# A mixture-of-experts stage: row transfers sent out for two tiles behind one holding operation, and results laid out so that each partition reads 64 tokens in a row

## The chip, the cores and the metric

The kernel runs on one core of a Trainium2 chip. The metric is device time in microseconds of one execution. The kernel before was timed in three runs. One further execution was profiled, and its trace is what is read below. Engine names: PE is TensorE, PEld its weight load, DVE is VectorE, ACT is ScalarE, POOL is GpSimd, SP is SyncE, which here only issues DMAs.

## The reference

The reference is a two-layer decoder block on x of shape 128 x 64 x 128 (8192 tokens of 128 floats): six sublayers, each added to the residual stream after a layer norm. They are a rotary self-attention, a cross-attention, a gated feed-forward, a relative-position attention, a second cross-attention, and a mixture of eight experts with two choices per token. The change is in the last of them, whose reference is

```python
logits = xt @ Wr + br
pr, idx = jax.lax.top_k(logits, 2)
w = jax.nn.softmax(pr, axis=-1)
onehot = jax.nn.one_hot(idx, W1.shape[0], dtype=x.dtype)
cw = jnp.einsum('tk,tke->te', w, onehot)
y = jnp.zeros_like(xt)
for e in range(W1.shape[0]):
    h = jax.nn.silu(xt @ W1[e] + b1[e]) * (xt @ W2[e] + b2[e])
    y = y + (h @ W3[e] + b3[e]) * cw[:, e:e + 1]
```

## The kernel before

The tokens stand in 64 tiles of 128 tokens, one token per partition, and stay in `x_sb` for the whole kernel. Each engine has a program of its own that goes through the sublayers a, b, c, d, e and m in turn; inside a sublayer, `pipeline` runs its stages over the tiles with fixed lags, and semaphores order the engines. All float32, except for masks and counts.

The mixture, m, has three parts that follow each other.

**Routing.** DVE normalizes the tiles into `x_all`, PE transposes them and computes the router's logits, and DVE picks two experts per token and computes for each of the two choices a row of the buffer `sorted_rows` in HBM (`place`), in batches of `BATCH = 8` tiles. ACT, in `row_out`, copies each tile twice into a slot of `rows_out` (`SLOTS = 4` slots, each with a row of 132 floats per choice) and adds the row's destination (`dest_sb`) as its 129th word. POOL, in `spread_out`, waits for the batch's places and the tile's two copies, executes a small operation named `hold` (a 128 x 1 multiplication that carries these waits and counts itself in `held_out`), and then issues two indirect DMAs, one per choice, that scatter 128 rows of 528 B each to `sorted_rows`. `row_out` for a tile waits until the DMAs of the tile four before it have landed. Between batches POOL also computes the reciprocal roots for a later batch (`powers`). Behind its last `row_out`, ACT computes an exponential of the second scores (L787), and behind that DVE works out which expert each of the 136 sorted tiles belongs to (L888 to L916, the semaphore `assigned`). SP waits for all scatters to land and then for `assigned`, and starts to load the sorted tiles.

**Experts.** 136 sorted tiles run through PE (`row_xpose`, `up`, `down`), ACT and DVE; in `spread_y` POOL scatters each tile's 128 results to `y_tok` in HBM by the destination that travelled with the row. The destination of choice c of token p of tile t is row c * 8192 + t * 128 + p, 512 B each. Rows that only pad a tile go to a separate area behind.

**Combining.** For each of 16 groups of four tiles SP loads the results of both choices (256 KB each) into `y_back` (`BACK = 4` slots), DVE adds them, weighted, to `x_sb` (`combine`, eight operations per group, L961), and SP stores the group's output (256 KB). SP's order of work in this part is

```python
for n in range(tiles // SLOTS + 2):
    if n < tiles // SLOTS:
        at_least(sp, s["mixed"], SLOTS * (n - BACK + 1))
        # two loads of group n
    if n >= 2:
        m = n - 2
        sp.wait_ge(s["mixed"], SLOTS * (m + 1))
        # one store of group m
```

so that, since SP works in order, the loads of group n are issued behind the store of group n - 3.

The buffers of the mixture are views of one array `arena` of 14 * 1024 floats per partition; `spare` gives the offset of each user.

Of the kernel before, what the change touches and what calls it, by code (L numbers as in the profile page):

```python
# [32 lines left out]
P = 128  # L33
# [14 lines left out]
HK = H * S  # L48
HALF = HK // 2
# [9 lines left out]
TOP = 2  # L59
# [4 lines left out]
SLOTS = 4  # L64
RW = P + 4
BACK = 4
BATCH = 8
# [9 lines left out]
def at_least(eng, sem, value):  # L77

    if not isinstance(value, int) or value > 0:
        eng.wait_ge(sem, value)  # L80


def pipeline(eng, stages, tiles):

    deepest = max(lag for _, lag in stages)
    for s in range(tiles + deepest):
        for stage, lag in stages:  # L90
            if 0 <= s - lag < tiles:
                stage(s - lag, (s - lag) % SLOTS, (s - lag) // SLOTS)
# [23 lines left out]
def build(nc, x, ctx_in, mask, wpack, wqk, cols, headmask, order_no, rope, pos_e, neg_tri_t, neg_tri, before, etile_order, w1, w2, w3, b12,  # L116
          b3, wr, br, dest, out):
    tiles = x.shape[0] // P
# [21 lines left out]
    with ExitStack() as ctx:  # L140
        def sb(name, shape, dt=F32):
            return ctx.enter_context(nc.sbuf_tensor(name, shape, dt))

        def sem(name):
            return ctx.enter_context(nc.semaphore(name))
# [54 lines left out]
        x_all = arena[:, 0:tiles * P]  # L200
# [2 lines left out]
        negtri_f = arena[:, 2 * HK + 2 * P:2 * HK + 2 * P + S]  # L203
        mask_f = arena[0:tiles, 2 * HK + 3 * P:2 * HK + 4 * P]

        spare = {"a": 6 * HK, "c": 6 * HK, "zeros": 9 * HK + HALF, "rows": 12 * HK, "experts": 4 * HK}

        def in_arena(user, shape):
            at = spare[user]
            spare[user] += int(np.prod(shape[1:]))  # L210
            names = "uvw"[0:len(shape) - 1]
            return arena[:, at:spare[user]].rearrange(f"p ({' '.join(names)}) -> p {' '.join(names)}", **dict(zip(names, shape[1:])))
# [31 lines left out]
        dest_sb = sb("dest_sb", [P, TOP * tiles + SLOTS])  # L244
# [11 lines left out]
        place = sb("place", [P, tiles, TOP], U32)  # L256
# [5 lines left out]
        w_now = arena[:, 8 * HK:10 * HK].rearrange("p (n m f) -> p n m f", n=2, m=2)  # L262
        gates = arena[:, 5 * HK:6 * HK].rearrange("p (n k) -> p n k", n=2)
        rows_T, y_sb = xn, o_sb
        rows_out = in_arena("rows", [P, SLOTS, TOP, RW])
        rows_in = in_arena("experts", [P, SLOTS, RW])
        y_back = arena[:, 0:BACK * TOP * SLOTS * P].rearrange("p (n c t d) -> p n c t d", n=BACK, c=TOP, t=SLOTS)

# [7 lines left out]
        sorted_rows = nc.dram_tensor("sorted_rows", [room * P, RW], F32, kind="Internal").ap()  # L276
        y_tok = nc.dram_tensor("y_tok", [(TOP * tiles + SLOTS) * P, P], F32, kind="Internal").ap()
# [43 lines left out]
        spread_rows = [sem(f"spread_rows{k}") for k in range(SLOTS)]  # L321
        row_ld = [sem(f"row_ld{k}") for k in range(SLOTS)]
        y_st = [sem(f"y_st{k}") for k in range(SLOTS)]
        y_ld = [sem(f"y_ld{k}") for k in range(BACK)]
# [27 lines left out]
        def _(sp):  # L352
# [6 lines left out]
            q = tiles // 4  # L359
# [18 lines left out]
            for name in order:  # L378
# [7 lines left out]
                if name == "d":  # L386
# [4 lines left out]
                    for k in range(SLOTS):  # L391
                        rows = pos_dram[k].rearrange("(r n) -> r n", n=ROW)
# [21 lines left out]
            s, L = moe.sem, moe.lags  # L414
# [12 lines left out]
            sp.wait_ge(s["assigned"], 2)  # L427
            pipeline(sp, [(load_rows, L["load"])], etiles)

            y_t = y_tok.rearrange("(t p) d -> p t d", p=P)  # L430
            for k in range(SLOTS):
                sp.wait_ge(y_st[k], 16 * (etiles // SLOTS))
            for n in range(tiles // SLOTS + 2):
                if n < tiles // SLOTS:
                    at_least(sp, s["mixed"], SLOTS * (n - BACK + 1))
                    for c in range(TOP):
                        first = c * tiles + n * SLOTS
                        sp.dma_start(y_back[:, n % BACK, c, :, :], y_t[:, first:first + SLOTS, :]).then_inc(y_ld[n % BACK], 16)
                if n >= 2:
                    m = n - 2  # L440
                    sp.wait_ge(s["mixed"], SLOTS * (m + 1))
                    sp.dma_start(out_t[:, m * SLOTS:(m + 1) * SLOTS, :], xo[:, m * SLOTS:(m + 1) * SLOTS, :]).then_inc(out_sem, 16)
# [21 lines left out]
        def _(pool):  # L464
# [52 lines left out]
            for name in order:  # L517
                u = subs[name]
                s, L = u.sem, u.lags
# [57 lines left out]
                def hold(signal, t):  # L577

                    at_least(pool, s[signal], t)
                    pool.tensor_tensor(held[:, :], half[:, 0:1], half[:, 0:1], ALU.mult).then_inc(s[signal], 1)  # L580
# [5 lines left out]
                    pool.wait_ge(s["rstd_self"], n + 1)  # L586
                    pool.tensor_tensor(rstd_all[:, at], veps_all[:, at], half[:, 0:1].broadcast_to([P, BATCH]), ALU.pow).then_inc(s["rstd"], 1)

                def spread_out(t, k, q):

                    pool.wait_ge(s["placed"], t // BATCH + 1)
                    pool.wait_ge(s["row_out"], t + 1)
                    pool.wait_ge(s["row_dest"], t + 1)
                    hold("held_out", t)
                    for c in range(TOP):
                        pool.indirect_dma_start(sorted_rows, bass.IndirectOffsetOnAxis(ap=place[:, t, c:c + 1], axis=0), rows_out[:, k, c, :], None)\  # L596
                            .then_inc(spread_rows[k], 16)

                def spread_y(t, k, q):
                    pool.wait_ge(s["y"], t + 1)  # L600
# [5 lines left out]
                if name == "a":  # L606
                    stages = [(qk_power, L["pow"]), (rope_straight, L["units"]), (norm_power, L["ln"])]
                elif name == "c":
                    pool.wait_ge(shared["scores"], 2 * tiles)
                    split_biases()  # L610
                    stages = [(k_square, L["rk"]), (norm_power, L["ln"])]
                elif name == "m":
                    for n in range(3):
                        powers(n)
                    pool.wait_ge(rows_zero, 16 * FILLS)
                    for n in range(batches):
                        for t in range(n * BATCH, (n + 1) * BATCH):
                            spread_out(t, t % SLOTS, t // SLOTS)
                        if n + 3 < batches:
                            powers(n + 3)  # L620
                    pool.wait_ge(s["held_out"], tiles)
                    pipeline(pool, [(spread_y, L["store"])], etiles)
                    continue
                else:
                    stages = ([(diagonal, L["kbd"])] if name == "b" else []) + [(spread, L["kbd"])] + \
                             ([(shift, L["s"])] if name == "d" else []) + [(norm_power, L["ln"]), (scale_rows, L["ln"])]
# [4 lines left out]
        def _(act):  # L631
            for name in order:
                u = subs[name]
                s, L = u.sem, u.lags
# [117 lines left out]
                    act.copy(xT[:, k, :], bank[:, 4 * (t % 2), 0:P]).then_inc(s["xT"], 1)  # L752

                def row_out(t, k, q):
                    at_least(act, spread_rows[k], 16 * TOP * q)
                    act.wait_ge(s["xn"], t + 1)
                    act.copy(rows_out[:, k, :, 0:P], x_all[:, bass.ds(t * P, P)].unsqueeze(1).broadcast_to([P, TOP, P])).then_inc(s["row_out"], 1)
                    act.copy(rows_out[:, k, :, P], dest_sb[:, TOP * t:TOP * t + TOP]).then_inc(s["row_dest"], 1)

                def rows_T_out(t, k, q):  # L760
                    act.wait_ge(s["row_xpose"], t + 1)
# [638 lines left out]
def constants(tiles):  # L1400

    i = np.arange(S)
    theta = 1.0 / 10000.0 ** (np.arange(0, DH, 2, dtype=np.float32) / DH)
    freqs = np.outer(i.astype(np.float32), theta.astype(np.float32)).astype(np.float32)
    cos = np.concatenate([np.cos(freqs), np.cos(freqs)], -1)
    sin = np.concatenate([-np.sin(freqs), np.sin(freqs)], -1)
    rope = np.tile(np.concatenate([cos, sin], -1), (SEQ, 1)).astype(np.float32)
    inv_freq = 1.0 / 10000.0 ** (2.0 * np.arange(P // 2, dtype=np.float32) / P)
    ang = (i.astype(np.float32)[:, None] * inv_freq.astype(np.float32)[None, :]).astype(np.float32)
    pos_e = np.concatenate([np.sin(ang), np.cos(ang)], -1).T.astype(np.float32)  # L1410
    headmask = np.concatenate([np.arange(P)[:, None] % S // DH == np.arange(HG)[None, :],
                               np.arange(P)[:, None] % RB // DH == np.arange(HR)[None, :]], 1).astype(np.float32)
    neg_tri_t = np.tile(np.where(i[:, None] > i[None, :], NEG, 0.0).astype(np.float32), (2, SEQ))
    neg_tri = np.tile(np.where(i[None, :] > i[:, None], NEG, 0.0).astype(np.float32), (SEQ, 1))
    order_no = np.tile(np.concatenate([np.arange(E), np.arange(tiles) * P, np.arange(E) * tiles * P]).astype(np.float32), (P, 1))
    etile_order = np.arange(TOP * tiles + E, dtype=np.float32)[None, :]
    before = np.triu(np.ones((P, P), np.float32), 1)
    row = np.arange(P, dtype=np.float32)[:, None]
    choice, tile = np.arange(TOP) * (tiles * P), np.arange(tiles) * P
    dest = row + (choice[None, :] + tile[:, None]).reshape(1, -1).astype(np.float32)  # L1420
    dump = TOP * tiles * P + SLOTS * (row % (P // SLOTS)) + np.arange(SLOTS)[None, :]
    dest = np.concatenate([dest, dump], 1)
    return dict(dest=dest.astype(np.float32), order_no=order_no, etile_order=etile_order, before=before, rope=rope, pos_e=pos_e, headmask=headmask,
                neg_tri_t=neg_tri_t, neg_tri=neg_tri)
# [45 lines left out]
```

## Time and profile before

| | us |
|---|---|
| median of three runs | 2085.27 (2084.1 to 2086.78) |
| profiled execution, its own time | 2085.28 |
| its span, first to last instruction | 2083.5 |
| routing, first hold to first sorted load | 1461.09 to 1644.36 |
| experts, to the start of the last scatter of results | 1644.36 to 2033.93 |
| combining, first load of results to the end | 2036.27 to 2083.5 |

The span is what the trace covers; 1.78 us of the execution's time lie around it. The three last rows are read from the timeline of the trace. The median and the profiled execution differ by 0.01 us.

### The profile page before, as it was taken

What the parts mean: (1) busy time and instruction counts of PE and PEld (TensorE: products, weight loads), DVE (VectorE), ACT (ScalarE), POOL (GpSimd) and SP (SyncE); (2) the same over time, 40 slices, a digit from 0 to 9 for tenths busy, and PEclk for the clock granted to TensorE, in tenths of its full rate; (3) what the DMA queues carried; (4) which work ended last, traced back from release to release, by engine and by line L of the source; (5) the groups of instructions that cost most, each with busy time, mean ns of one, the idle gap of its engine ahead of it and who ended that gap; (6) DMA issues with size and microseconds to landing.
All of it is one profiled execution on the core that took longest, in us unless ns stands there. A gap on an engine that the chain in (4) does not pass through costs nothing.

```text
span 2083.5 us, 65939 instructions
## 1 busy us (share of the span) xinstructions
PE 1679.0 (81%) x21973; PEld 1436.0 (69%) x22036; DVE 1520.7 (73%) x4033; ACT 1285.5 (62%) x4062; POOL 1440.6 (69%) x2001
## 2 busy tenths in 40 slices
PE   3888888799999766899999799997222399999990
PEld 3777777678888554666666588886211399999990
DVE  3666666578888796788887588887542488888886
ACT  3777777556666586888887477774222366666650
POOL 7999999577777475888887566662788555555550
PEclk9999999999999997999999899998555699999995
DMA  9950000000000001666666100000111111111118
GB/s 337 384 205 2 2 2 2 7 17 18 18 19 18 2 2 52 201 207 204 204 208 207 37 19 19 19 19 4 43 47 50 43 49 51 49 49 51 50 43 246
DMA packets 115464, 167.14 MB, mean 80 GB/s; under 512 B 14466, under 2 KB 73411, under 8 KB 114883
## 3 DMA queue, kind: packets, MB, share of 16 engines
q1 hardware_dynamic: 106690, 145.35, 22.8%
q0 software_dynamic: 8448, 17.58, 2.5%
q8 instruction: 189, 3.10, 0.6%
q14 instruction: 137, 1.11, 0.2%
HBM read 72.39 MB, written 90.49 MB: 78 GB/s over the span
## 4 chain that ended last, share of the span: by engine, by line
PE 37%; POOL 10%; DVE 6%; issue 4%; DMA 2%; ACT 1%; SPq 0%; POOLq 0%; DVEq 0%; ACTq 0%
PE bank L1150 12%; PE bank L1158 6%; POOL sorted_rows L596 6%; PE bank L1285 5%; PE bank L1299 5%; POOL arena L554 3%; DVE arena L1056 3%; PE bank L1242 2%; PE bank L1201 2%; DVE mx L1061 2%; PE bank L1317 1%; DMA arena<-y_tok 1%; PE bank L1215 1%; PE bank L1273 1%; PE bank L1138 1%
## 5 line engine op out<-in xcount | busy, mean ns | idle before, releaser
L724 ACT ACTIVATE arena<-bank 128x512 f32<-128x512 f32 x384 | 230.5, 600 | 194.7 <-PE bank L1285 194.4
L1299 PE MATMUL bank<-v,arena 128*64 128x64 f32 x8192 | 295.0, 225 | 0.0
L1299 PEld LDWEIGHTS bank<-v,arena 128*64 128x64 f32 x8192 | 259.6, 138 | 39.1 <-issue 30.6
L1150 PE MATMUL bank<-xn,arena 128*128 128x128 f32 x2176 | 268.1, 277 | 1.0 <-ACT arena L769 1.0
L1285 PE MATMUL bank<-w_sb,arena 128*128 128x128 f32 x1536 | 244.9, 282 | 24.7 <-POOL arena L554 19.3
L560 POOL TENSOR_TENSOR root<-ss,half 128x20 f32<-128x20 f32 x64 | 262.3, 4098 | 0.0
L1150 PEld LDWEIGHTS bank<-xn,arena 128*128 128x128 f32 x2176 | 256.5, 194 | 1.2 <-issue 1.2
L1285 PEld LDWEIGHTS bank<-w_sb,arena 128*128 128x128 f32 x1536 | 165.7, 142 | 99.9 <-POOL arena L554 47.8
L694 ACT COPY v<-bank 64x64 f32<-64x64 f32 x1024 | 216.1, 211 | 20.0
L454 POOL TENSOR_TENSOR arena<-kT,headmask_sb 128x512 f32<-128x512 f32 x192 | 199.6, 1040 | 10.7 <-ACT kT L678 5.8
L604 POOL DMA_INDIRECT y_tok<-o_sb,y_to x136 | 171.8, 1263 | 23.7 <-DVE y_to L929 18.9
L1068 DVE TENSOR_REDUCE mx<-bank 128x16 f32<-128x1024 f32 x128 | 156.1, 1219 | 40.0 <-PE bank L1247 30.0
L524 POOL TENSOR_TENSOR veps<-mv,eps 128x1 f32<-128x1 f32 x320 | 60.6, 189 | 167.7 <-DVE mv L1001 167.7
L773 ACT ACTIVATE arena<-arena 128x512 f32<-128x512 f32 x136 | 85.8, 631 | 142.8 <-DVE arena L935 142.8
L1262 PE MATMUL bank<-arena 128*128 128x128 f32 x1024 | 136.7, 277 | 40.9 <-DVE arena L458 40.6
L1089 DVE TENSOR_TENSOR x_sb<-x_sb,bank 128x128 f32<-128x128 f32 x256 | 73.2, 286 | 129.7 <-PE bank L1299 114.9
L540 POOL TENSOR_SCALAR xn<-x_sb,mv,rstd 128x128 f32<-128x128 f32 x192 | 153.1, 798 | 20.0
L534 POOL TENSOR_TENSOR rstd<-veps,half 128x1 f32<-128x1 f32 x256 | 151.6, 592 | 20.1
L580 POOL TENSOR_TENSOR held<-half 128x1 f32<-128x1 f32 x200 | 38.7, 194 | 179.5 <-DVE o_sb L950 171.7
L1071 DVE TENSOR_TENSOR arena<-bank,mx 128x1024 f32<-128x1024 f32 x128 | 156.7, 1224 | 4.4
L554 POOL TENSOR_TENSOR arena<-arena,mx 128x1024 f32<-128x1024 f32 x64 | 121.8, 1902 | 54.1 <-DVE mx L1061 54.1
L596 POOL DMA_INDIRECT sorted_rows<-arena,place x128 | 126.3, 986 | 30.2 <-issue 21.0
(189 smaller groups left out, 4480.6 us busy)
## 6 DMA issues: line engine op xcount, KB each, us to landing
sorted_rows<-arena SPq DMA_DIRECT2D x5, 6864.0 KB, 49.7
pos_dram<-arena SPq DMA_DIRECT2D x64, 512.0 KB, 2.9
arena<-pos_dram SPq DMA_DIRECT2D x128, 256.0 KB, 4.2
arena<-sorted_rows SPq DMA_DIRECT2D x136, 66.0 KB, 1.8
ctx_sb<-in_ctx_in SPq DMA_DIRECT2D x128, 64.0 KB, 1.8
arena<-y_tok SPq DMA_DIRECT2D x32, 256.0 KB, 4.0
w_sb<-in_w SPq DMA_DIRECT2D x3, 2048.0 KB, 14.6
out<-x_sb SPq DMA_DIRECT2D x16, 256.0 KB, 3.5
```

Source lines behind the costliest of these rows:

```text
L454: eng.tensor_tensor(kbn[:, k % 2, :, :, :], kT[:, k, :, :].unsqueeze(2).broadcast_to([P, SEQ, HR, S]), headmask_sb[:, HG:].unsqueeze(1).un ...
L554: pool.tensor_tensor(probs[:, k % 2, :].rearrange("p (h k) -> p h k", k=S), total[t % 2].rearrange("p (h k) -> p h k", k=S), mx[:, k, :].u ...
L560: pool.tensor_tensor(root[:, k, :], ss[:, k, :], half[:, 1:1 + H + KV], ALU.pow).then_inc(s["qk_root"], 1)
L596: pool.indirect_dma_start(sorted_rows, bass.IndirectOffsetOnAxis(ap=place[:, t, c:c + 1], axis=0), rows_out[:, k, c, :], None)\
L604: pool.indirect_dma_start(y_tok, bass.IndirectOffsetOnAxis(ap=y_to[:, n:n + 1], axis=0), y_sb[:, k, :], None).then_inc(y_st[k], 16)
L694: act.copy(half_rows(v, hh)[:, b, :, hh, 0:DH], half_rows(v_ps, b)[:, :, hh, :]).then_inc(s["v_out"], 1)
L724: act.activation(pT[:, k % 2, half * HALF:(half + 1) * HALF], bank[:, 7, :], ACT.Exp, scale=SCALE).then_inc(s["pT_out"], 1)
L1068: dve.tensor_reduce(mx_r, src, AX.X, ALU.max).then_inc(s["max"], 1)
L1071: dve.tensor_tensor(probs[:, k % 2, :].rearrange("p (r h k) -> p r h k", r=R, k=S), src, mx_r.unsqueeze(3).broadcast_to([P, R, HR, S]), AL ...
L1150: mm = pe.matmul(bank[:, 1 + 2 * (k % 2) + n, c * P:(c + 1) * P], w_now[:, k % 2, n, c * P:(c + 1) * P], rows_T[:, k, :], start=True, stop ...
L1285: mm = pe.transpose(bank[:, 7, g % (PAIRS // 2) * P:(g % (PAIRS // 2) + 1) * P], probs[:, k % 2, g * P:(g + 1) * P], ident)
L1299: mm = pe.matmul(half_rows(pv_ps, b)[:, g * PVW:g * PVW + PVN], pT[:, k % 2, g * P + b * S:g * P + (b + 1) * S], v2[:, k, b * PVB + g * PV ...
```

## The change

`rows_out` gets eight slots in place of four and moves from offset 12 * HK to 9 * HK of the arena (HK = 1024). `spread_out` now takes a pair of tiles: one set of waits (for the copies of both tiles), one `hold`, then four indirect DMAs. The four semaphores `spread_rows` now count pairs, and `row_out` waits for the pair four before its own, that is, for tiles 2p - 8 and 2p - 7 where the pair is tiles 2p and 2p + 1. The destination of a result becomes row c * 8192 + p * 64 + t, so that the 64 tokens of a partition lie behind one another; the loads in the combining part are written as a view in which the four tokens of a partition in a group are contiguous (2048 B), with 32,768 B from one partition to the next.

```diff
-        spare = {"a": 6 * HK, "c": 6 * HK, "zeros": 9 * HK + HALF, "rows": 12 * HK, "experts": 4 * HK}
+        spare = {"a": 6 * HK, "c": 6 * HK, "zeros": 9 * HK + HALF, "rows": 9 * HK, "experts": 4 * HK}
...
-        rows_out = in_arena("rows", [P, SLOTS, TOP, RW])
+        rows_out = in_arena("rows", [P, 2 * SLOTS, TOP, RW])
...
-            y_t = y_tok.rearrange("(t p) d -> p t d", p=P)
+            y_t = y_tok[0:TOP * tiles * P, :].rearrange("(c p t) d -> p c t d", c=TOP, p=P)
...
-                        first = c * tiles + n * SLOTS
-                        sp.dma_start(y_back[:, n % BACK, c, :, :], y_t[:, first:first + SLOTS, :]).then_inc(y_ld[n % BACK], 16)
+                        sp.dma_start(y_back[:, n % BACK, c, :, :], y_t[:, c, n * SLOTS:(n + 1) * SLOTS, :]).then_inc(y_ld[n % BACK], 16)
...
-                def spread_out(t, k, q):
-
-                    pool.wait_ge(s["placed"], t // BATCH + 1)
-                    pool.wait_ge(s["row_out"], t + 1)
-                    pool.wait_ge(s["row_dest"], t + 1)
-                    hold("held_out", t)
-                    for c in range(TOP):
-                        pool.indirect_dma_start(sorted_rows, bass.IndirectOffsetOnAxis(ap=place[:, t, c:c + 1], axis=0), rows_out[:, k, c, :], None)\
-                            .then_inc(spread_rows[k], 16)
+                def spread_out(pair):
+
+                    pool.wait_ge(s["placed"], 2 * pair // BATCH + 1)
+                    pool.wait_ge(s["row_out"], 2 * pair + 2)
+                    pool.wait_ge(s["row_dest"], 2 * pair + 2)
+                    hold("held_out", pair)
+                    for t in (2 * pair, 2 * pair + 1):
+                        for c in range(TOP):
+                            pool.indirect_dma_start(sorted_rows, bass.IndirectOffsetOnAxis(ap=place[:, t, c:c + 1], axis=0),
+                                                    rows_out[:, t % (2 * SLOTS), c, :], None).then_inc(spread_rows[pair % SLOTS], 16)
...
-                        for t in range(n * BATCH, (n + 1) * BATCH):
-                            spread_out(t, t % SLOTS, t // SLOTS)
+                        for pair in range(n * BATCH // 2, (n + 1) * BATCH // 2):
+                            spread_out(pair)
...
-                    at_least(act, spread_rows[k], 16 * TOP * q)
+                    pair, n = t // 2, t % (2 * SLOTS)
+                    at_least(act, spread_rows[pair % SLOTS], 16 * TOP * 2 * (pair // SLOTS))
...
-    choice, tile = np.arange(TOP) * (tiles * P), np.arange(tiles) * P
-    dest = row + (choice[None, :] + tile[:, None]).reshape(1, -1).astype(np.float32)
+    choice, tile = np.arange(TOP) * (tiles * P), np.arange(tiles)
+    dest = row * tiles + (choice[None, :] + tile[:, None]).reshape(1, -1).astype(np.float32)
```

## Rows read from the trace of the kernel before

**Rows 1.** The page: the span and the chain that ended last, by engine.

```profile
span 2083.5 us, 65939 instructions
PE 37%; POOL 10%; DVE 6%; issue 4%; DMA 2%; ACT 1%; SPq 0%; POOLq 0%; DVEq 0%; ACTq 0%
```

**Rows 2.** Timeline of POOL in the routing part: start, length, line, idle before.

```profile
1467.16 0.20 POOL L580 TENSOR_TENSOR held<-half 128x1 f32<-128x1 f32 x1
1467.53 0.98 POOL L596 DMA_INDIRECT sorted_rows<-arena,place  x1 [0.16 <-POOL held L580]
1468.81 0.96 POOL L596 DMA_INDIRECT sorted_rows<-arena,place  x1 [0.30 <-issue]
1469.80 0.20 POOL L580 TENSOR_TENSOR held<-half 128x1 f32<-128x1 f32 x1
...
1472.43 0.20 POOL L580 TENSOR_TENSOR held<-half 128x1 f32<-128x1 f32 x1
```

**Rows 3.** Timeline of all engines at the end of routing.

```profile
1631.55 0.40 ACT L757 COPY arena<-arena 128x256 f32<-128x256 f32 x1 [2.15 <-DMA sorted_rows<-arena,place]
...
1631.96 0.25 ACT L787 ACTIVATE top<-top 128x64 f32<-128x64 f32 x1
1632.31 0.20 DVE L888 TENSOR_SCALAR top<-top 128x64 f32<-128x64 f32 x1 [29.01 <-ACT top L787]
...
1637.05 1.28 DVE L908 TENSOR_TENSOR v<-spans,etile_no 1x1088 f32<-1x1088 f32 x1
1637.15 2.02 POOL L596 DMA_INDIRECT sorted_rows<-arena,place  x1 [0.30 <-issue]
...
1640.84 1.34 POOL L596 DMA_INDIRECT sorted_rows<-arena,place  x1 [0.30 <-issue]
...
1643.01 0.22 DVE L916 CAST row_tile<-row_tile_f 1x136 int32<-1x136 f32 x1
1644.36 15.57 SPq L423 DMA_DIRECT2D arena<-sorted_rows  x8
```

**Rows 4.** The chain of waits at that place: start, length, what.

```profile
1640.84 2.66 DMA sorted_rows<-arena,place
```

**Rows 5.** Timeline of POOL at the first scatter.

```profile
1461.09 0.19 POOL L580 TENSOR_TENSOR held<-half 128x1 f32<-128x1 f32 x1 [6.21 <-DVE place L872]
1461.94 1.24 POOL L596 DMA_INDIRECT sorted_rows<-arena,place  x1 [0.66 <-issue]
```

**Rows 6.** Timeline of DVE and SP in the combining part.

```profile
2036.27 3.23 SPq L438 DMA_DIRECT2D arena<-y_tok  x6
2040.04 2.19 DVE L961 SCALAR_TENSOR_TENSOR x_sb<-arena,top,x_sb 128x128 f32<-128x128 f32 x8 [6.53 <-DMA arena<-y_tok]
...
2076.30 4.46 DVE L961 SCALAR_TENSOR_TENSOR x_sb<-arena,top,x_sb 128x128 f32<-128x128 f32 x16 [0.83 <-DMA arena<-y_tok]
```

**Rows 7.** Stretches: length, busy us of PE, PEld, DVE, ACT, POOL; PEclk, DMA share, GB/s.

```profile
10.00:20.00 10.00, 0.78 (x2) 0.36 (x2) 1.62 (x8) 0.19 (x1) 3.74 (x13) 1.00 1.06 291
30.00:40.00 10.00, 4.25 (x16) 3.39 (x17) 4.99 (x19) 4.61 (x23) 9.69 (x11) 1.00 1.04 407
60.00:80.00 20.00, 15.92 (x188) 14.20 (x192) 13.83 (x48) 14.58 (x59) 19.45 (x19) 1.00 1.06 384
2052.00:2062.00 10.00, 0.00 (x0) 0.00 (x0) 8.43 (x32) 0.00 (x0) 0.00 (x0) 0.50 1.05 298
...
1750.00:1850.00 100.00, 100.00 (x899) 100.00 (x898) 84.38 (x217) 62.83 (x108) 51.95 (x72) 1.00 0.18 50
```

**Rows 8.** Timeline of SP: what it issued for the first three of those stretches.

```profile
11.16 6.97 SPq L361 DMA_DIRECT2D x_sb<-in_x  x3
18.18 5.28 SPq L367 DMA_DIRECT2D w_sb<-in_w  x2
28.21 80.03 SPq L375 DMA_DIRECT2D sorted_rows<-arena  x5
```

**Rows 9.** DMA issues: out and in, count, KB each, median us to landing.

```profile
arena<-sorted_rows SPq DMA_DIRECT2D x136, 66.0 KB, 1.8
ctx_sb<-in_ctx_in SPq DMA_DIRECT2D x128, 64.0 KB, 1.8
arena<-y_tok SPq DMA_DIRECT2D x32, 256.0 KB, 4.0
...
y_tok<-o_sb,y_to POOLq DMA_INDIRECT x136, 2.6
```

**Rows 10.** Timeline of POOL in the experts part.

```profile
1673.02 0.18 POOL L580 TENSOR_TENSOR held<-half 128x1 f32<-128x1 f32 x1 [1.13 <-DVE o_sb L950]
1673.35 1.32 POOL L604 DMA_INDIRECT y_tok<-o_sb,y_to  x1 [0.15 <-DVE y_to L929]
1675.80 0.18 POOL L580 TENSOR_TENSOR held<-half 128x1 f32<-128x1 f32 x1 [1.13 <-DVE o_sb L950]
```

More of the change, by code:

```diff
@@ L616, in _ @@
                     for n in range(batches):
-                        for t in range(n * BATCH, (n + 1) * BATCH):
-                            spread_out(t, t % SLOTS, t // SLOTS)
+                        for pair in range(n * BATCH // 2, (n + 1) * BATCH // 2):
+                            spread_out(pair)
                         if n + 3 < batches:
                             powers(n + 3)
-                    pool.wait_ge(s["held_out"], tiles)
+                    pool.wait_ge(s["held_out"], tiles // 2)
                     pipeline(pool, [(spread_y, L["store"])], etiles)
@@ L754, in row_out @@
                 def row_out(t, k, q):
-                    at_least(act, spread_rows[k], 16 * TOP * q)
+                    pair, n = t // 2, t % (2 * SLOTS)
+                    at_least(act, spread_rows[pair % SLOTS], 16 * TOP * 2 * (pair // SLOTS))
                     act.wait_ge(s["xn"], t + 1)
-                    act.copy(rows_out[:, k, :, 0:P], x_all[:, bass.ds(t * P, P)].unsqueeze(1).broadcast_to([P, TOP, P])).then_inc(s["row_out"], 1)
-                    act.copy(rows_out[:, k, :, P], dest_sb[:, TOP * t:TOP * t + TOP]).then_inc(s["row_dest"], 1)
+                    act.copy(rows_out[:, n, :, 0:P], x_all[:, bass.ds(t * P, P)].unsqueeze(1).broadcast_to([P, TOP, P])).then_inc(s["row_out"], 1)
+                    act.copy(rows_out[:, n, :, P], dest_sb[:, TOP * t:TOP * t + TOP]).then_inc(s["row_dest"], 1)
                 def rows_T_out(t, k, q):
```

## The prediction

> **What bounds the kernel now.** I read the page first [rows 1]: the chain that ended last has PE in it for 37% of the span, POOL for 10%. Shares over the whole span say little here, since the change touches only the mixture, so I then read the chain of waits and the timeline of the mixture's three parts one by one.
>
> *Routing* is paced by POOL. Its timeline [rows 2] shows a period of 2.63 us per tile (held at 1467.16, 1469.80, 1472.43) with hardly a gap: hold 0.20, gap 0.16, first scatter 0.98, gap 0.30, second scatter 0.96, gap 0.03. The gap of 0.30 is put down to "issue": POOL waits there for nothing the profile shows. ACT is the one that waits: each copy L757 starts behind an idle time of some 2.15 us that a landing scatter ends [rows 3]. So POOL is not held up by the four slots; the slots are held up by POOL.
>
> *Experts* are paced by PE, which is busy 100 us of 100 (the last row of [rows 7]) with one tile in 2.79 us (1673.02 to 1675.80 on POOL, [rows 10]).
>
> *Combining* looks like DVE work, since a group of eight additions takes 2.19 us and 16 groups 35.0. But DVE starts at 2040.04 and ends at 2080.76, 40.7 us [rows 6], so it idles 5.7 us, always until a load of results lands. From the first group to the last (2078.53) there are 15 steps of 2.57 us. The stretches show why [rows 7]: between 2052 and 2062 the DMA engines' share is 1.05, that is, they are full, at 298 GB/s; a group moves 524,288 B in and 262,144 B out.
>
> **The hold.** Per pair one hold goes. Before, a pair takes 5.27 us (1467.16 to 1472.43). After it: one tile with a hold as now, 2.63 to 2.64, and two scatters without, each 0.30 + 0.96 = 1.26, in all 5.16. A hold with its two small gaps costs 0.39 and the 0.30 gap that two scatters leave between them comes in its place; that is why so little is won. 0.11 by 32 pairs is 3.5 us; if the third scatter lasts 0.98 as the first does now, 0.09 and 2.9 us. I take 3.2. Three scatters in a row are nowhere in this trace. The bad end for the new gap is the longest issue gap of the stage, 0.66 behind its first hold [rows 5]: in place of 0.30 it would make the pair 5.16 + 0.36 = 5.52, 0.25 longer than now, and cost 8 us. I take 0.30, because it is the gap between two scatters [rows 2], which the new gap is too, and the 0.66 stands once, behind a hold. The good end is 3.5.
>
> **The eight slots.** The two copies a pair needs must be there when POOL comes to it. They wait for the pair four before, whose last scatter was issued about three pairs, 15 us, earlier and lands in some 2.5 us, so POOL never waits for ACT. At the first scatter (1461.09, behind the places of the first batch) two copies are needed, and ACT makes them ahead as now: no change.
>
> What the slots do change is the end of routing, and without that the 3.2 us would be lost. Two things let SP start the sorted loads at 1644.36. The last scatter lands at 1640.84 + 2.66 = 1643.50 [rows 4]. And `assigned` comes at 1643.23, the end of L916 [rows 3], by a chain of DVE that runs 10.9 us from L888, which waited 29.01 us for ACT's L787, which stands behind the last copy, which waited for the scatter of tile 59. The two are only 0.27 us apart: with four slots, a faster POOL would have met the second one. With eight, the last copy waits for tile 55, four tiles or 10.5 us earlier, so `assigned` comes near 1630 and is covered. What is late next is POOL alone. DVE's long one-row operations (L908 and its like, 1.28 each) stretched two of POOL's scatters at the end, to 2.02 and 1.34 [rows 3], 1.06 and 0.38 above 0.96. After the change they fall into the middle of POOL's stream and should stretch as many scatters there; I count them as unchanged, at 1.4 us either way. Routing: -3.2 (from -3.5 to +8). All behind it moves up with it.
>
> **The new destinations, writing.** The scatters of results stay 136, with the same rows of 512 B, to addresses 32,768 B apart from partition to partition. `y_sb` has four slots, so a slot is needed again 4 x 2.79 = 11.2 us after it was filled; hold, gap and scatter take 0.18 + 0.15 + 1.32 = 1.65 [rows 10] and the landing 2.6 [rows 9]. Some 7 us of cover remain, so a landing may grow to about 9.5 us before DVE, and then PE, waits. I count nothing.
>
> **The new destinations, reading.** A load keeps its 256 KB, now 128 pieces of 2048 B in place of 512 of 512 B. Nothing in the combining part shows such a load; three stretches from the kernel's start show full DMA engines with other pieces [rows 7, 8]. The loads of x, in 512 B rows, run at 291 GB/s and a share of 1.06, as in combining. The weights, in 16 KB rows, at 407. The filling of `sorted_rows` from a pattern of 2112 B, at 384. The last is nearest in size, though it writes. So a group takes 524 / 384 + 262 / 298 = 1.37 + 0.88 = 2.25 us (kB by GB/s, over 1000) of the DMA engines, beside 2.19 of DVE. The store keeps its 512 B pieces. I take 2.25 a step: 15 x (2.57 - 2.25) = 4.8 us. The first group's loads come 1.76 - 1.37 = 0.4 us earlier (524 kB at 298 and at 384). Together 5.2. Bounds: 0 if size does not matter; at the other end DVE alone paces, 15 x (2.57 - 2.19) = 5.7, and the first loads at 407 GB/s give 0.5: 6.2.
>
> The Trainium skill, "DMA: Bandwidth & Descriptors", Specifications, has a rule against this gain: transfers of 512 B and more already run at line rate. By that rule the reading would give nothing, and the sum would be the hold's share alone, near 2082.1. The rows speak against it (291 beside 384 and 407 at an equal share), but with other tensors and other traffic, so it stays a rival.
>
> **The sum.** The profiled execution took 2085.28, its span 2083.5, and 0.01 lies between it and the median. 2085.28 - 3.2 - 5.2 = 2076.9.
>
> **Rivals.**
> *The pieces don't matter* (or the load is still cut into 512 B, so that the change does not do what it says): the DMA engines stay the bound and combining keeps its 40.7 us. For it: the store is still in 512 B pieces and takes a third of the bytes. Against it: [rows 7]. Time 2085.28 - 3.2 = 2082.1. Chance 0.15, a part of the gain included.
> *The hold was not in the way*: gaps between scatters grow to what the hold took, 0.39 in place of 0.30, or a little more. For it: "issue" has no visible cause. Time 2085.28 - 5.2 = 2080.1; chance 0.12. Both rivals together, no change: 0.03.
> *The pitch slows the results' loads*: 32,768 B between the pieces of one load brings them to the same parts of HBM. If loads ran at half of 384, a group would take 2.73 + 0.88 = 3.61, and combining 15 x (3.61 - 2.57) = 15.6 more, in all 2085.28 - 3.2 + 15.6 = 2097.7. It decides from where it eats up routing's gain: 3.2 / 15 = 0.21 a step, that is 2.78 us, 1.90 of it for the loads, at 276 GB/s or less. Against it: the loads of the context have the very same pitch (8192 floats a row) in 512 B pieces, and 64 KB of them land in 1.8 us, as 66 KB of contiguous rows do [rows 9]. Those are single loads, not full engines. Chance 0.06. The Trainium skill, "DMA: Bandwidth & Descriptors", Latency and other measured facts, tells of such slowing at row pitches that are large powers of two, measured there from 512 KiB on; the pitch here is 32 KiB, and no row here shows a larger one.
> My forecast, both gains within their bounds: 0.64.
>
> **How the numbers follow.** The likeliest case alone spans 2074.8 (routing 3.5, combining 6.2, and 0.8 for the stretched scatters) to 2079.5. Taking in the first two rivals gives 2074 to 2082.5, which leaves out no change, the slow pitch and a few tenths beside. About 0.2% (4.2 us) can be told from no change. Faster than 2081.1: the forecast 0.64, the hold's rival 0.11, a part of the first 0.03, 0.78. Within: 0.15. Slower: 0.07.
>
> **What the changed profile would show.** The holds become 32 fewer; pairs of tiles on POOL 5.16 us apart with gaps of 0.30 between all four scatters; L787 on ACT some 10 us earlier, and SP's first sorted load near 1641.2. Experts keep 2.79 us a tile. In combining the packets fall by 32 x 384 = 12,288, loads land sooner than their median of 4.0 now [rows 9], the share falls to about 1, and DVE idles under 1.5 us between groups. Wrong would be: gaps above 0.39 on POOL, L888 still the last before the sorted loads, PE gaps among the experts from late scatters, or DVE steps still at 2.5 us.

## The result, and the profile after

The changed kernel takes 2080.86 us (median of 16 runs) beside 2085.47 for the kernel before on the same chips: ratio 0.9977, 95% interval 0.997 to 0.9985, 4.6 us less. The forecast was 8.4 us less. The profiled execution took 2080.67 us, its span is 2078.7. By the mixture's parts, read from the timelines of the two profiled executions:

| us | before | after | difference | forecast |
|---|---|---|---|---|
| start to first hold | 1461.09 | 1461.33 | +0.24 | 0 |
| routing, first hold to first sorted load | 183.27 | 180.01 | -3.26 | -3.2 |
| experts, to first load of results | 391.91 | 392.01 | +0.10 | 0 |
| combining, to the end | 47.23 | 45.35 | -1.88 | -5.2 |
| DVE idle between groups of the combining part | 5.73 | 4.92 | -0.81 | |

The first row varies from one profiled execution to the next by up to 3.3 us (1461.09 to 1464.36 in the ten of this study), though nothing of it was changed (only the last kernel of the study has a longer memset in it). Routing repeats closely: 179.85 to 180.01 in the six kernels that share its program. Combining repeats less well: 44.52 to 45.35 in three kernels that share its program (changed, layout half alone, four slots). So the experiments below are read by parts first, and a difference of less than 1 us in combining counts as scatter.

POOL in the routing part, after, the same view as [rows 2]:

```profile
1472.46 0.20 POOL L579 TENSOR_TENSOR held<-half 128x1 f32<-128x1 f32 x1
1472.82 0.99 POOL L596 DMA_INDIRECT sorted_rows<-arena,place  x1 [0.16 <-POOL held L579]
1474.11 0.95 POOL L596 DMA_INDIRECT sorted_rows<-arena,place  x1 [0.30 <-issue]
1475.37 0.96 POOL L596 DMA_INDIRECT sorted_rows<-arena,place  x1 [0.30 <-issue]
1476.64 0.96 POOL L596 DMA_INDIRECT sorted_rows<-arena,place  x1 [0.30 <-issue]
1477.61 0.21 POOL L579 TENSOR_TENSOR held<-half 128x1 f32<-128x1 f32 x1
```

A pair takes 5.15 us (1472.46 to 1477.61) where it took 5.27. The gap that stands in the place of the hold is the 0.30 that two scatters always leave between them.

The end of routing, after, the same view as [rows 3]:

```profile
1618.96 0.25 ACT L788 ACTIVATE top<-top 128x64 f32<-128x64 f32 x1
...
1623.69 1.28 DVE L909 TENSOR_TENSOR v<-spans,etile_no 1x1088 f32<-1x1088 f32 x1
1623.79 2.02 POOL L596 DMA_INDIRECT sorted_rows<-arena,place  x1 [0.30 <-issue]
1625.01 1.27 DVE L911 TENSOR_REDUCE expert_f<-v 1x136 f32<-1x1088 f32 x1
1626.11 0.96 POOL L596 DMA_INDIRECT sorted_rows<-arena,place  x1 [0.30 <-issue]
...
1626.71 1.27 DVE L914 TENSOR_TENSOR v<-v,spans 1x1088 f32<-1x1088 f32 x1
1627.38 1.45 POOL L596 DMA_INDIRECT sorted_rows<-arena,place  x1 [0.30 <-issue]
...
1629.65 0.22 DVE L917 CAST row_tile<-row_tile_f 1x136 int32<-1x136 f32 x1
...
1638.18 0.96 POOL L596 DMA_INDIRECT sorted_rows<-arena,place  x1 [0.30 <-issue]
1641.34 18.35 SPq L423 DMA_DIRECT2D arena<-sorted_rows  x9
```

ACT's exponential, now L788, stands 13 us earlier than in [rows 3], the assignment is done at 1629.87 and waits for POOL's last scatter.

The combining part, after, as in [rows 6]: SP (loads L437, stores L441) and DVE.

```profile
2033.35 2.71 SPq L437 DMA_DIRECT2D arena<-y_tok  x6
2036.67 8.49 DVE L962 SCALAR_TENSOR_TENSOR x_sb<-arena,top,x_sb 128x128 f32<-128x128 f32 x32 [6.11 <-DMA arena<-y_tok]
...
2046.59 6.39 DVE L962 SCALAR_TENSOR_TENSOR x_sb<-arena,top,x_sb 128x128 f32<-128x128 f32 x24 [1.42 <-DMA arena<-y_tok]
...
2073.80 2.19 DVE L962 SCALAR_TENSOR_TENSOR x_sb<-arena,top,x_sb 128x128 f32<-128x128 f32 x8 [0.58 <-DMA arena<-y_tok]
```

DVE now runs four or three groups without a gap (x32, x24). Three waits of 1.31 to 1.44 us and two of 0.17 and 0.58 make up its 4.92 us, where before it waited 0.15 to 1.2 us at eleven of the groups. From the first to the last group it takes 15 steps of (2073.80 - 2036.67) / 15 = 2.48 us: 0.09 less than before, not 0.32. Of the 1.4 us that the steps gain, 0.8 is idle time; the rest comes from the longer runs, in which a group takes 2.12 us (four in 8.49) and not 2.19. The DMA engines, stretches as in [rows 7]:

```profile
2040.00:2050.00 10.00, 0.00 (x0) 0.00 (x0) 8.58 (x33) 0.00 (x0) 0.00 (x0) 0.50 0.98 315
2050.00:2060.00 10.00, 0.00 (x0) 0.00 (x0) 8.39 (x33) 0.00 (x0) 0.00 (x0) 0.50 0.97 310
```

The pieces have become larger: the page counts 103174 packets in the whole run, before 115464, so 12,290 fewer (forecast 12,288). The engines' share fell from 1.05 to 0.97, yet they carry hardly more. And the loads land as late as ever (last columns: KB each, median us to landing, as in [rows 9]):

```profile
arena<-y_tok SPq DMA_DIRECT2D x32, 256.0 KB, 3.9
```

This speaks against the engines alone as the bound of this part. The chain of waits of the changed kernel, one piece per line (start, length, what), shows one turn of what is:

```profile
2036.67 4.30 DVE x_sb L962 x16
2040.97 0.02 issue
2040.99 0.39 SPq L441
2041.38 0.04 issue
2041.42 0.51 SPq L437
2041.93 0.04 issue
2041.97 4.59 DMA arena<-y_tok
2046.56 0.02 issue
2046.59 3.50 DVE x_sb L962 x13
```

Two groups are added; SP, which waited for the second of them, stores it, issues the two loads that stand behind that store, and the second of these lands 4.59 us after its issue. From the end of the second group (2040.97) to the load's use (2046.59) are 5.62 us, and only two more groups, 4.2 us, lie ready to be added meanwhile. The rest, 1.42, is DVE's wait.

### The profile page after: what moved, and what is told of

The parts are those of the page before. It is cut to its first block, busy times and chain, and to the rows that moved or that the text cites. A ratio compares the mean times of both kernels' runs of the same rounds, so it can differ in the third digit from the quotient of the medians.

```text
span 2078.7 us, 65902 instructions
## 1 busy us (share of the span) xinstructions
PE 1691.1 (81%) x22036; PEld 1435.1 (69%) x22036; DVE 1519.5 (73%) x4033; ACT 1286.5 (62%) x4062; POOL 1437.7 (69%) x1969
## 2 busy tenths in 40 slices
DMA packets 103174, 167.13 MB, mean 80 GB/s; under 512 B 14465, under 2 KB 57026, under 8 KB 102594
## 4 chain that ended last, share of the span: by engine, by line
PE 37%; POOL 9%; DVE 7%; issue 4%; DMA 2%; ACT 1%; SPq 0%; POOLq 0%; DVEq 0%; ACTq 0%
PE bank L1151 12%; PE bank L1159 6%; POOL sorted_rows L596 5%; PE bank L1286 5%; PE bank L1300 5%; POOL arena L553 3%; DVE arena L1057 3%; PE bank L1243 2%; PE bank L1202 2%; DVE mx L1062 2%; PE bank L1318 1%; DMA arena<-y_tok 1%; PE bank L1216 1%; PE bank L1274 1%; DVE x_sb L962 1%
## 5 line engine op out<-in xcount | busy, mean ns | idle before, releaser
L579 POOL TENSOR_TENSOR held<-half 128x1 f32<-128x1 f32 x168 | 32.1, 191 | 177.2 <-DVE o_sb L951 170.3
L1159 PE MATMUL bank<-w_sb,arena 128*128 x1088 | 143.9, 275 | 1.7 <-DVE o_sb L951 1.7
```

Of the source, the lines that this page charges most:

```text
L1159: mm = pe.matmul(bank[:, 6, 0:P], hid[:, k, c * P:(c + 1) * P], w3_sb[:, bass.ds(first + c * P, P)], start=(c == 0), stop=(c == CH - 1))
```

## The experiments

Two theories for the missing 3.3 us. **Order**: the loads go out only two groups ahead, behind a store that waits, and cannot arrive in time whatever the engines carry. **Engines**: the DMA engines still are the bound, at a higher rate than I had worked out. Beside these: whether the two halves of the change add up, whether the pitch of 32 KiB slows the loads, and whether the eight slots do what the prediction says. All ratios are to the kernel before, from 5 runs each of the kernels with later stores or with stores on ACT and 11 of the others (the changed kernel's as above, from 16); parts as in the table above, each from one profiled execution.

| kernel | ratio, 95% interval | routing | combining | DVE idle |
|---|---|---|---|---|
| changed | 0.9977, 0.997 to 0.9985 | 180.01 | 45.35 | 4.92 |
| routing half alone | 0.9985, 0.9976 to 0.9994 | 179.90 | 46.91 | 5.20 |
| layout half alone | 0.9991, 0.9982 to 1.0 | 183.29 | 44.52 | 4.08 |
| later stores | 0.9952, 0.9938 to 0.9966 | 179.87 | 40.35 | 0.35 |
| later stores, 512 B pieces | 0.9963, 0.995 to 0.9977 | 179.91 | 43.65 | 2.01 |
| stores on ACT | 0.9952, 0.9938 to 0.9965 | 179.85 | 40.38 | 0.15 |
| pitch 2 KiB | 0.998, 0.9971 to 0.9989 | 179.90 | 45.56 | 5.06 |
| four slots | 0.9978, 0.9969 to 0.9987 | 179.84 | 44.86 | 4.30 |
| one hold for four tiles, later stores | 0.9941, 0.9928 to 0.9955 | 178.22 | 40.96 | 0.96 |

**The routing half alone.** The changed kernel with the old destinations and the old loads:

```diff
-            y_t = y_tok[0:TOP * tiles * P, :].rearrange("(c p t) d -> p c t d", c=TOP, p=P)
+            y_t = y_tok.rearrange("(t p) d -> p t d", p=P)
...
-    dest = row * tiles + (choice[None, :] + tile[:, None]).reshape(1, -1).astype(np.float32)
+    dest = row + (choice[None, :] + tile[:, None]).reshape(1, -1).astype(np.float32)
```

> The routing half alone: one hold for two tiles and eight slots, with the results laid out and loaded as before. Theory (the two halves add up): routing ends 3.2 us earlier, combining keeps its 47.2 us, ratio 0.9985. Rival (the halves need each other, for instance because a later part gives the time back): ratio 0.9995 or above.

Ratio 0.9985; routing 179.90, combining 46.91. The hold's 3.2 us are there (3.37 here) and nothing gives them back.

**The layout half alone.** The kernel before with the three edits of the diff that concern `y_tok` and `dest`, the reverse of the above.

> The layout half alone: new destinations and loads of 2048 B pieces, with a hold for every tile and four slots. Theory (the halves add up): routing as before, combining 45.4 us as in the changed kernel, ratio 0.9991. Rival (scatters or loads at a pitch of 32 KiB cost something elsewhere that the routing half hides): ratio at or above 1.

Ratio 0.9991, an interval that reaches 1.0; routing 183.29, combining 44.52, where 45.4 was expected. The halves add up: 0.9985 x 0.9991 = 0.9976, and the whole change has 0.9977. The intervals reach some 0.0009, or 1.9 us, to either side, so a small price that one half hides in the other is not excluded by the ratios. The parts show none: the experts take 391.28 us in the routing half and 391.82 in the layout half, beside 391.91 before.

**Later stores.** SP's loop of the changed kernel runs one turn longer and stores one group later, so that the loads of group n stand behind the store of group n - 4, for which `BACK = 4` makes them wait anyway:

```diff
-            for n in range(tiles // SLOTS + 2):
+            for n in range(tiles // SLOTS + 3):
...
-                if n >= 2:
-                    m = n - 2
+                if n >= 3:
+                    m = n - 3
```

> The changed kernel with each store of the combining part one group later in SP's order, so that the loads of group n go out behind the store of group n - 4 and not n - 3. Theory (order: loads of some 4 us go out only two groups of 2.2 us ahead, behind a store that waits): DVE's idle between groups falls from 4.9 us to under 1, combining from 45.4 to about 41, ratio to the kernel before 0.9957. Rival (the DMA engines are the bound, 2.3 to 2.4 us a group): idle stays at 4 us or more, ratio 0.9975.

The same bytes, pieces and instructions; combining falls to 40.35 and DVE's idle to 0.35. The timeline of DVE in this kernel:

```profile
2039.35 2.19 DVE L962 SCALAR_TENSOR_TENSOR x_sb<-arena,top,x_sb 128x128 f32<-128x128 f32 x8 [6.17 <-DMA arena<-y_tok]
...
2041.72 14.79 DVE L962 SCALAR_TENSOR_TENSOR x_sb<-arena,top,x_sb 128x128 f32<-128x128 f32 x56 [0.18 <-DMA arena<-y_tok]
...
2056.68 16.90 DVE L962 SCALAR_TENSOR_TENSOR x_sb<-arena,top,x_sb 128x128 f32<-128x128 f32 x64 [0.17 <-DMA arena<-y_tok]
```

Fifteen of sixteen groups run in two blocks with 0.17 us between them. And the engines, which at a share of 0.97 looked nearly full, carry more:

```profile
2040.00:2050.00 10.00, 0.00 (x0) 0.00 (x0) 9.82 (x38) 0.00 (x0) 0.00 (x0) 0.50 1.03 344
2050.00:2060.00 10.00, 0.00 (x0) 0.00 (x0) 9.83 (x38) 0.00 (x0) 0.00 (x0) 0.50 1.07 359
2060.00:2070.00 10.00, 0.00 (x0) 0.00 (x0) 10.00 (x39) 0.00 (x0) 0.00 (x0) 0.50 1.07 374
```

344 to 374 GB/s in place of 310 to 315. This decides for the order. The loads do not land sooner, their median is 4.3 us; but three groups, 6.4 us, now lie ahead of each.

**Later stores with 512 B pieces.** The same edit on the routing half alone.

> The same later stores with the old layout, that is with loads in 512 B pieces, and the routing half of the change. If order alone is the bound, the size of the pieces does not matter and combining falls to about 41 us here too, ratio 0.9957. If engines full of 512 B pieces are the bound (786 kB at 298 to 319 GB/s, 2.5 to 2.6 us a group), combining stays at 46 to 47, ratio 0.9983.

43.65: between the two numbers that the theories gave. Order alone brings 3.3 us here too (46.91 to 43.65), and then something else stops it. DVE's waits come back, at every second group in this stretch:

```profile
2054.59 4.48 DVE L963 SCALAR_TENSOR_TENSOR x_sb<-arena,top,x_sb 128x128 f32<-128x128 f32 x16 [0.71 <-DMA arena<-y_tok]
...
2059.66 4.45 DVE L963 SCALAR_TENSOR_TENSOR x_sb<-arena,top,x_sb 128x128 f32<-128x128 f32 x16 [0.59 <-DMA arena<-y_tok]
...
2064.46 4.49 DVE L963 SCALAR_TENSOR_TENSOR x_sb<-arena,top,x_sb 128x128 f32<-128x128 f32 x16 [0.34 <-DMA arena<-y_tok]
```

and the engines, at a share as high as in the kernel with large pieces, carry less:

```profile
2040.00:2050.00 10.00, 0.00 (x0) 0.00 (x0) 9.91 (x38) 0.00 (x0) 0.00 (x0) 0.50 1.14 326
2050.00:2060.00 10.00, 0.00 (x0) 0.00 (x0) 8.60 (x33) 0.00 (x0) 0.00 (x0) 0.50 1.07 315
2060.00:2070.00 10.00, 0.00 (x0) 0.00 (x0) 9.11 (x35) 0.00 (x0) 0.00 (x0) 0.50 1.08 318
```

At that rate a group of 786 kB takes 2.4 to 2.5 us, more than DVE's 2.1 to 2.2. What holds the rate down is not shown. The engines are one candidate. SP's issuing is another, since from 2043.32 to 2070 SP pauses for no more than 0.05 us between two transfers:

```profile
2058.04 0.91 SPq L442 DMA_DIRECT2D out<-x_sb  x1
2058.99 1.43 SPq L438 DMA_DIRECT2D arena<-y_tok  x2
2060.47 0.69 SPq L442 DMA_DIRECT2D out<-x_sb  x1
2061.20 1.43 SPq L438 DMA_DIRECT2D arena<-y_tok  x2
2062.68 1.08 SPq L442 DMA_DIRECT2D out<-x_sb  x1
```

With large pieces and the same order a store takes 0.39 to 0.47 us to issue and two loads mostly 1.0, and SP waits 0.2 to 0.9 us for DVE in every group. The stores have the same pieces in both kernels and yet take longer to issue here, so SP may itself be held up by what it issues to; no run separates the two.

So the size of the pieces does matter, by 3.3 us of combining (43.65 to 40.35; the intervals of the two ratios overlap, so this rests on the parts), but only once the order no longer holds the loads back; with the old order it gives the 1.6 us between 46.91 and 45.35, or up to 2.7 in the layout half alone (47.23 to 44.52).

**Stores on ACT.** The changed kernel, its stores taken out of SP's loop and issued by ACT behind its expert stages:

```diff
+                    for m in range(tiles // SLOTS):
+                        act.wait_ge(s["mixed"], SLOTS * (m + 1))
+                        act.dma_start(out_t[:, m * SLOTS:(m + 1) * SLOTS, :], xo[:, m * SLOTS:(m + 1) * SLOTS, :]).then_inc(out_sem, 16)
```

> The changed kernel with the stores of the combining part issued by ACT, which has nothing else to do there, so that no store stands ahead of a load in SP's order. Theory (order): DVE's idle between groups under 1 us, combining about 40.4 as with the later stores. Rival (it was the time at which the stores run, not the order): idle 2 us or more.

Here each store runs as soon as its group is done, as in the changed kernel, and combining is 40.38. Behind the first group (2038.77 to 2040.96) DVE stands still for 0.15 us, and then no more:

```profile
2041.11 31.74 DVE L963 SCALAR_TENSOR_TENSOR x_sb<-arena,top,x_sb 128x128 f32<-128x128 f32 x120
```

It is the place of the store in SP's order that cost, not the time at which it runs.

**Pitch 2 KiB.** Each load reads one contiguous block:

```diff
-            y_t = y_tok[0:TOP * tiles * P, :].rearrange("(c p t) d -> p c t d", c=TOP, p=P)
+            y_t = y_tok[0:TOP * tiles * P, :].rearrange("(c n p t) d -> p c n t d", c=TOP, p=P, t=SLOTS)
...
-                        sp.dma_start(y_back[:, n % BACK, c, :, :], y_t[:, c, n * SLOTS:(n + 1) * SLOTS, :]).then_inc(y_ld[n % BACK], 16)
+                        sp.dma_start(y_back[:, n % BACK, c, :, :], y_t[:, c, n, :, :]).then_inc(y_ld[n % BACK], 16)
```

> The changed kernel with loads of the same size and the same 2048 B pieces, but from one contiguous block each, 2 KiB from partition to partition and not 32 KiB; the loads then bring the wrong tokens' results. If the pitch makes the loads slow, their median landing falls from 3.9 to about 3 us and combining from 45.4 to 42 or less. If it does not, combining stays within 1 us of 45 (the layout half alone gave 44.5).

Combining 45.56 beside 45.35, landings (min, median, max) as in the changed kernel, whose median is 3.9:

```profile
DMA to landing us min/median/max: 2.6/3.8/5.2
```

Loads at a pitch of 32 KiB cost nothing that shows here, with the stores in their old place. That rival falls.

**Four slots.** The changed kernel with `rows_out` as small as before; a copy waits for the pair two before:

```diff
-                    pair, n = t // 2, t % (2 * SLOTS)
-                    at_least(act, spread_rows[pair % SLOTS], 16 * TOP * 2 * (pair // SLOTS))
+                    back, n = t // 2 - 2, t % SLOTS
+                    if back >= 0:
+                        act.wait_ge(spread_rows[back % SLOTS], 16 * TOP * 2 * (back // SLOTS + 1))
```

> The changed kernel with four slots again: one hold for two tiles, but a copy waits for the pair two before its own, so that the exponential behind the last copy waits for tile 59's scatter as before. Theory of the prediction (the chain over the exponential to the assignment meets a faster POOL): the sorted loads start only some 0.3 us earlier than before, routing 183.0 us. Rival (that chain hangs on POOL's own pace and moves with it): routing about 180.3, within 0.5 of the 180.0 of the changed kernel.

Routing 179.84, as with eight slots. At the end of its routing part the timeline shows the exponential as late in POOL's stream as before, the assignment done at 1641.07, and the loads at 1642.20:

```profile
1630.16 0.25 ACT L789 ACTIVATE top<-top 128x64 f32<-128x64 f32 x1
...
1640.85 0.22 DVE L918 CAST row_tile<-row_tile_f 1x136 int32<-1x136 f32 x1
...
1642.20 3.75 SPq L423 DMA_DIRECT2D arena<-sorted_rows  x5
```

and its chain of waits the last scatter, which lands at 1638.57 + 2.76 = 1641.33:

```profile
1638.57 2.76 DMA sorted_rows<-arena,place
```

The two are 0.26 us apart, as the 0.27 before: counted from the first hold (1462.36 in this execution, 1461.09 before) both have moved by 3.4 us, since the exponential waits for a scatter of POOL, which is itself earlier.

**One hold for four tiles, with the later stores.** Sixteen slots, one hold and eight scatters, SP's loop as in the later stores, and the memset of the arena at the start over 1024 floats more:

```diff
+                    pool.wait_ge(s["placed"], 4 * four // BATCH + 1)
+                    pool.wait_ge(s["row_out"], 4 * four + 4)
+                    pool.wait_ge(s["row_dest"], 4 * four + 4)
+                    hold("held_out", four)
+                    for t in range(4 * four, 4 * four + 4):
```

> The changed kernel with the later stores, and with one hold for four tiles and sixteen slots (a memset at the start covers 1024 floats more). Theory (each hold that goes gives 0.1 us): 16 holds fewer, routing 180.0 - 1.7 = 178.3, combining 40.4, ratio to the kernel before 0.9945. Rival (five or more scatters in a row need a longer gap): routing 180 or more.

Routing 178.22 (1.65 less than the later stores' 179.87, 0.10 for each of 16 holds), so the rival of a longer gap falls. Combining is 40.96, which the scatter of that part does not tell from the 40.35 of the later stores alone. 2074.46 us in the median, ratio 0.9941: the fastest of the study, 11.4 us below the kernel before by the medians of these runs, and some 7 below the changed one by the two ratios.

## Why the prediction was right or wrong

**Right: direction, range, and the routing term.** The time lies in the range of 2074 to 2082.5, on the side forecast, but above the likeliest case's own 2074.8 to 2079.5. It lies inside because the range took in the first two rivals. The total alone even fits *The hold was not in the way* (2080.1) better than the forecast (2076.9); only the parts show that the hold's share came in full and most of the loads' share did not.

- *The hold*: 32 holds, 0.10 us each, forecast -3.2, measured -3.26. The price came from reading which gap takes the hold's place, and one hold for four tiles gave the same price again.
- *The stretched scatters*: forecast to move and cost the same. They do, to 0.11 us: 2.02 and 1.45 now, 2.02 and 1.34 in [rows 3].
- *Writing*: the scatters of results land in 2.6 us (median) as in [rows 9], and the experts take 392.01 beside 391.91.
- *The first loads of results*: DVE starts 3.32 us behind the first load, 0.45 sooner than the 3.77 of [rows 6]; forecast 0.4.

**Wrong: the steps of the combining part.** The step that failed is "I take 2.25 a step", and with it the 4.8 us of 15 x (2.57 - 2.25). The measured step is 2.48, a gain of 1.4. The prediction had named this as a sign of being wrong, "DVE steps still at 2.5 us"; DVE's idle time, forecast under 1.5 us, is 4.92. I had read the engines' share of 1.05 [rows 7] as the bound and replaced their rate. But the rate of a stage that waits for its own loads is also set by how early they are issued. SP's order was before me, loads of group n behind the store of group n - 3, and I gave it no price: store, two issues and landing, 4.4 to 5.9 us at the five groups that waited, against two groups of DVE, 4.2 to 4.4. That wait was at work already before the pieces became larger: with the old pieces, the later stores alone give 3.3 us (46.91 to 43.65), at a higher rate (315 to 326 GB/s) than the 298 that I took for full engines. With later stores and large pieces the step comes out at DVE's pace, and combining falls by 6.9 us (47.23 to 40.35), beyond the prediction's end of 6.2, which had counted DVE at 2.19 us a group where unbroken runs take 2.12. With the order mended, the size of the pieces is worth 3.3 us of the 5.2 that I had given it.

**Wrong: the need for eight slots.** The prediction's "without that the 3.2 us would be lost" does not hold: four slots give the same routing time. Both paths to the sorted loads hang on POOL's stream, so they move together; I had held one still. The chain did move away (assignment at 1629.87), it just was not needed.

**The rivals.** *The pieces don't matter*: the truth of the combining part lies between this rival and my forecast; the pieces did become 2048 B, and a third of the gain came. By the Trainium skill's rule of line rate from 512 B on ("DMA: Bandwidth & Descriptors", Specifications), the two kernels with later stores would be alike. They aren't: 315 to 326 GB/s with 512 B pieces, 344 to 374 with 2048, and 3.3 us. *The hold was not in the way*: fallen, the gap stayed 0.30. *The pitch*: fallen by the run with 2 KiB. That pieces 32 KiB apart lie in the same parts of HBM was this rival's supposition; no run shows it either way.

What remains of the loads' own time is not taken apart here: why a load of 256 KB still lands in some 4 us with pieces four times as large, while the engines carry more in another order (344 to 374 GB/s beside 310 to 315), no run of this study separates.

## What to carry to other kernels

Before a transfer is made faster, count how many steps ahead it is issued and what stands before it in its queue: the store that waits for a result holds back the loads behind it, and one turn in the order of issue was worth 3.3 us here with 512 B pieces and 5.0 with 2048 B pieces, beside 3.3 for the holds and 1.6 to 2.7 for the larger pieces in the old order. A DMA share near 1 is no proof that the engines are the bound: 0.97 carried 310 GB/s in the changed kernel, and 1.07 374 with nothing but another order. And of two chains that meet, ask whether both hang on the engine that gets faster before giving one of them a cover.

## What the runs showed of the hardware

A scatter on POOL that starts while DVE runs one of the long `tensor_tensor` operations at the end of routing, whose two inputs lie in SBUF, ends 0.84 to 0.85 us behind DVE's end: 1623.79 to 1625.81 beside L909's end at 1624.97, and 1627.38 to 1628.83 beside L914's at 1627.98. A `tensor_reduce` does not do it: in the kernel before, a scatter starts 0.20 us behind the start of L898, which runs on for 0.49 us, and takes its 0.96.

```profile
1634.32 0.69 DVE L898 TENSOR_REDUCE spans<-v 128x8 f32<-128x512 f32 x1
1634.52 0.96 POOL L596 DMA_INDIRECT sorted_rows<-arena,place  x1 [0.31 <-issue]
```

This agrees with the Trainium skill, "SBUF — State Buffer", Who interferes with whom: a DVE instruction with two SBUF inputs contends with a GpSimd instruction that reads SBUF, a reduction never does. The same section tells of a probe in which `tensor_tensor` did not stall a DMA; here scatters of 0.96 us were stretched to 2.02 and 1.45, and the measurement decides. Which of its accesses the scatter waits for, no run shows.
